# Staircase sums of the second half: blocks of A as weights, seven columns of E streamed, then transposed; three tiles take two blocks

**Profiler page.** One profiled execution on the slowest core, in us unless ns is written; L12 is line 12 of the kernel. 1 busy time (PEld: TensorE's weight loads), 2 busy tenths in 40 slices (PEclk: granted clock), 3 DMA queues, 4 the chain that ended last, 5 costly groups with the idle time before them and its releaser, 6 DMA issues.

```text
span 308.6 us, 5025 instructions
## 1 busy us (share of the span) xinstructions
PE 273.2 (89%) x1635; PEld 155.1 (50%) x1635; DVE 224.5 (73%) x363; ACT 190.1 (62%) x245; POOL 96.0 (31%) x95
## 2 busy tenths in 40 slices
PE   8793589788699999999999999999999726999994
PEld 3592337233244544544454445444444202999994
DVE  0778899999789989987985789898797710052275
ACT  2498068698899986959586788879688630000001
POOL 6501277998884644500000000066000063000000
PEclk9855556999999999999999999999999986999998
DMA  5000599707665343510000000001000053201111
GB/s 169 1 2 2 146 322 387 303 3 219 181 201 156 93 139 88 158 63 0 0 2 0 0 2 0 0 29 43 0 2 1 0 170 106 66 2 36 34 36 34
DMA packets 13940, 24.65 MB, mean 80 GB/s; under 512 B 1760, under 2 KB 8288, under 8 KB 13920
## 3 DMA queue, kind: packets, MB, share of 16 engines
q0 software_dynamic: 5632, 18.88, 19.1%
q1 hardware_dynamic: 8288, 5.50, 6.1%
HBM read 21.23 MB, written 3.15 MB: 79 GB/s over the span
## 4 chain that ended last, share of the span: by engine, by line
PE 62%; DVE 7%; ACT 6%; POOL 5%; issue 4%; DMA 4%; ACTq 1%; POOLq 0%; SPq 0%
PE ps L486 25%; PE ps L510 9%; PE ps L546 9%; PE ps L548 5%; PE ps L504 4%; POOL A L314 3%; PE ps L480 2%; PE ps L448 2%; PE ps L446 2%; PE ps L490 2%; DMA A<-adjT,perm 2%; POOL d_b L335 2%; ACT A L607 1%; ACT tmp L626 1%; DMA D<-d_b 1%
## 5 line engine op out<-in xcount | busy, mean ns | idle before, releaser
L486 PE MATMUL ps<-A,D 128*128 x372 | 86.3, 379 | 0.9 <-issue 0.2
L486 PEld LDWEIGHTS ps<-A,D 128*128 x372 | 36.2, 97 | 40.9 <-issue 10.1
L314 POOL DMA_INDIRECT A<-adjT,perm x31 | 45.5, 1468 | 28.3 <-DVE A L206 12.6
L335 POOL DMA_INDIRECT d_b<-crow,ranku x16 | 17.6, 1099 | 109.1 <-DVE crow L1014 71.0
L685 ACT ACTIVATE stage<-ps 128x1024 f32<-128x1024 f32 (+1 forms) x33 | 32.9, 997 | 25.8 <-PE ps L490 25.7
L996 DVE SCALAR_TENSOR_TENSOR stage<-ps,stage 128x1024 f32<-128x1024 f32 (+1 forms) x33 | 39.2, 1188 | 12.8 <-ACT stage L697 12.7
L546 PE MATMUL ps<-D,A 128*128 128x256 f16 x256 | 42.4, 273 | 1.0 <-DMA D<-d_b 1.0
L548 PE MATMUL ps<-D,A 128*128 128x128 f16 x256 | 42.3, 219 | 0.0
L1000 DVE SCALAR_TENSOR_TENSOR stage<-rrow,cfloor,stage 128x1024 f32<-128x1024 f32 (+1 forms) x33 | 41.3, 1252 | 1.3
L206 DVE SCALAR_TENSOR_TENSOR A<-A,ecol 128x1024 f16<-128x1024 f32 x31 | 38.8, 1277 | 1.0 <-ACT A L607 0.4
L687 ACT ACTIVATE stage<-stage,epst 128x1024 f32<-128x1024 f32 (+1 forms) x33 | 37.1, 1123 | 1.1
(11 more groups left out here) (187 smaller groups left out, 367.9 us busy)
## 6 DMA issues: line engine op xcount, KB each, us to landing
tmp<-xT SPq DMA_DIRECT2D x4, 256.0 KB, 4.1
d_xw<-stage SPq DMA_DIRECT2D x1, 1024.0 KB, 5.1
D<-d_b SPq DMA_DIRECT2D x4, 256.0 KB, 3.7
out<-crow SPq DMA_DIRECT2D x3, 256.0 KB, 2.3
A<-adjT,perm POOLq DMA_INDIRECT x31, 5.6
xws<-d_xw,perm POOLq DMA_INDIRECT x16, 3.6
d_b<-crow,ranku POOLq DMA_INDIRECT x16, 2.5
out<-crow SPq DMA_DIRECT2D x1, 128.0 KB, 1.8
```

Of the source, the lines that this page charges most:

```text
L314: nc.gpsimd.indirect_dma_start(out=raw[n], out_offset=None, in_=rows, in_offset=bass.IndirectOffsetOnAxis(ap=perm[:, 0, h, b:b + 1], axis= ...
L486: nc.tensor.matmul(num[bank + c], D[:, d, bass.ds(slot, 1), :], A[:, h, bass.ds(k, 1), a, c * W:(c + 1) * W], start=False, stop=False, ski ...
```

**Starting point.**

| | us |
|---|---|
| median of 3 runs | 309.93 (309.92 to 310.09) |
| the profiled execution | 310.36 |
| its span, first to last instruction | 308.6 |
| PE busy in the span | 273.2 (89%) |
| DVE busy | 224.5 (73%) |
| ACT busy | 190.1 (62%) |
| POOL busy | 96.0 (31%) |

**Computes.**

```python
XW = jnp.matmul(X, W)
s_col = jnp.matmul(XW, a[0, :f])
s_row = jnp.matmul(XW, a[0, f:])
Z1 = jax.nn.leaky_relu(s_row[:, None] + s_col[None, :], negative_slope=0.01)
den = jnp.exp(Z1)
num = jnp.matmul(A, den)
att = jnp.where(num != 0, den / jnp.where(num != 0, num, 1.0), 0.0)
H = jnp.matmul(A, jnp.matmul(att, XW))
# result: layernorm(x + H)
```

**Change tried.**

- The staircase sums of the first half stay (`add_sums`, now for it alone). For the second half `add_column_sums(b)` takes the eight 128 x 128 pieces of a block of A as weights and streams the seven columns of `E` that are not zero (six for the low part): 16 matmuls of 7 or 6 columns in the place of four of 512. The result stands with A's columns on the partitions, in PSUM banks 6 and 7 (`by_column`).
- ACT copies it to SBUF in two parts at the end of tile 13 (`turned`, in `crow`, f32), and PE turns it by eight transposes behind `add_num(14)` (`turn_sums`), into the same banks. From there it goes as before, with 112 rows (`SUMROWS`) in place of 128. `exp_row(1)` moves on ACT from tile 13 to tile 15.
- The tables `CAST_AT` and `SUMS_AT`: casts of two blocks at tiles 4, 6 and 8 (before: at 6), so that the last cast is at tile 11 and not 13. The sums of a block b stand up to two tiles earlier, and the last ones at tile 13, not 15.

```diff
-CAST_AT = ((1,), (2,), (3,), (4,), (5,), (6,), (7, 8), (9,), (10,), (11,), (12,), (13,), (14,), (15,))
+CAST_AT = ((1,), (2,), (3,), (4,), (5, 6), (7,), (8, 9), (10,), (11, 12), (13,), (14,), (15,))
-SUMS_AT = ((), (0,), (), (1,), (2,), (3,), (4,), (5,), (6,), (7, 8), (9,), (10,), (11,), (12,), (13, 14), (15,))
+SUMS_AT = ((), (0,), (1,), (2,), (3,), (4,), (5, 6), (7,), (8, 9), (10,), (11, 12), (13,), (14,), (15,), (), ())
+SUMROWS = 7 * NB
...
+        by_column = [ps[:, b, 0:4 * SUMROWS].rearrange("p (i b g) -> p i b g", i=4, b=NB) for b in (6, 7)]
+        turned = crow[:, 0:8 * SUMROWS].rearrange("p (c i g b) -> p c i g b", c=2, i=4, g=7)
...
+            def add_column_sums(b):
+
+                wait_lo(pe, NB + b)
+                for i in range(8):
+                    to = by_column[i // 4][:, i % 4, b, :]
+                    nc.tensor.matmul(to, A[:, 1, b, 0, i * P:(i + 1) * P], E[:, b, b:b + 6 * NB + 1:NB],
+                                     start=True, stop=False, skip_group_check=True)
+                    mm = nc.tensor.matmul(to[:, 0:6], A[:, 1, b, 1, i * P:(i + 1) * P], E[:, b, b:b + 5 * NB + 1:NB],
+                                          start=False, stop=True, skip_group_check=True)
                 if b == NB - 1:
-                    mm.then_inc(S["p_sums"], 1)
+                    mm.then_inc(S["p_columns"], 1)
+
+            def turn_sums():
+
+                for c in range(2):
+                    pe.wait_ge(S["turned"], 2)
+                    for i in range(4):
+                        mm = nc.tensor.transpose(ps[0:SUMROWS, 6 + c, i * P:(i + 1) * P], turned[:, c, i, :, :].rearrange("p g b -> p (g b)"),
+                                                 ident[:, :])
+                    mm.then_inc(S["p_sums2"], 1)
...
                     for b in SUMS_AT[t]:
-                        add_sums(NB + b)
+                        add_column_sums(b)
+                if t == NB - 2:
+                    turn_sums()
...
-                act.wait_ge(S["p_sums"], c // 2 + 1)
-                nc.scalar.copy(sums[0:R, c * W:(c + 1) * W], ps[0:R, sum_bank[c], :]).then_inc(S["sums_hi"], 1)
+                if c < 2:
+                    act.wait_ge(S["p_sums"], 1)
+                else:
+                    act.wait_ge(S["p_sums2"], c - 1)
+                nc.scalar.copy(sums[0:SUMROWS, c * W:(c + 1) * W], ps[0:SUMROWS, sum_bank[c], :]).then_inc(S["sums_hi"], 1)
...
                 if t == NB - 3:
+                    act.wait_ge(S["p_columns"], 1)
+                    act.wait_ge(S["d_z"], NS)
+                    act.wait_ge(S["w_exp"], NB)
+                    for c in range(2):
+                        nc.scalar.copy(turned[:, c, :, :, :], by_column[c].rearrange("p i b g -> p i g b")).then_inc(S["turned"], 1)
+                if t == NB - 1:
                     exp_row(1)
```

More of the change, by code:

```diff
@@ L192, in graph_attention_layernorm @@
             m_ready e_exp v d_z d_exp d_lo bias_ready w_exp w_hi w_lo num_ready
-            capped floors er sq_done ln_done exp_done num_read att_ready xw_hi xw_lo att_hi att_hi2 att_lo bt_added bt_sb bt3_sb b_t b_sb bt0_sb b_t0 b0_sb b_out
+            capped floors er sq_done ln_done exp_done num_read att_ready p_columns turned p_sums2 xw_hi xw_lo att_hi att_hi2 att_lo bt_added bt_sb bt3_sb b_t b_sb bt0_sb b_t0 b0_sb b_out
             b_lo b_in0 b_in1 b_in2 b_in3 h x_in var std y_ready stored""".split()
@@ L440, in add_sums @@
             def add_sums(n):
-                h, b = divmod(n, NB)
                 wait_lo(pe, n)
                 for c in range(2):
[L445 to L449, removed]
-                if b == NB - 1:
-                    mm.then_inc(S["p_sums"], 1)
+                    bank = sum_bank[c]
+                    nc.tensor.matmul(ps[0:R, bank, :], E[:, n, :], A[:, 0, n, 0, c * W:(c + 1) * W],
+                                     start=(n == 0), stop=False, skip_group_check=True)
+                    mm = nc.tensor.matmul(ps[0:R2, bank, :], E[:, n, 0:R2], A[:, 0, n, 1, c * W:(c + 1) * W],
+                                          start=False, stop=(n == NB - 1), skip_group_check=True)
+                if n == NB - 1:
+                    mm.then_inc(S["p_sums"], 1)
+            def add_column_sums(b):
[6 more added lines that the diff above has]
+                                          start=False, stop=True, skip_group_check=True)
+                if b == NB - 1:
+                    mm.then_inc(S["p_columns"], 1)
[6 more added lines that the diff above has]
+                    mm.then_inc(S["p_sums2"], 1)
             for n in range(NB):
@@ L479, in add_num @@
                     o = h * H + c * W
-                    nc.tensor.matmul(num[bank + c][:, 0:HW], wgt[0:R, J * P:(J + 1) * P], sums[0:R, o:o + HW],
+                    nc.tensor.matmul(num[bank + c][:, 0:HW], wgt[0:SUMROWS, J * P:(J + 1) * P], sums[0:SUMROWS, o:o + HW],
                                      start=True, stop=False, skip_group_check=True)
@@ L489, in add_num @@
                     o = h * H + c * W + HW
-                    mm = nc.tensor.matmul(num[bank + c][:, HW:W], wgt[0:R, J * P:(J + 1) * P], sums[0:R, o:o + HW],
+                    mm = nc.tensor.matmul(num[bank + c][:, HW:W], wgt[0:SUMROWS, J * P:(J + 1) * P], sums[0:SUMROWS, o:o + HW],
                                           start=False, stop=True, skip_group_check=True)
@@ L690, in _ @@
                     if t - 1 == NB:
-                        act.wait_ge(S["p_sums"], 2)
+                        act.wait_ge(S["p_columns"], 1)
                         act.wait_ge(S["lo_dve"], 2 * NB)
@@ L1003, in _ @@
                     if t == NB:
-                        dve.wait_ge(S["p_sums"], 2)
+                        dve.wait_ge(S["p_columns"], 1)
                         dve.wait_ge(S["lo_dve"], 2 * NB)
```

**Effect.** Run time went down by 0.7%.

| | before | after |
|---|---|---|
| median of 20 runs on the same chip, us | 310.28 | 308.02 (307.29 to 310.34) |
| ratio of after to before, 95% interval | | 0.993 (0.9917 to 0.9944) |
| the profiled execution | 310.36 | 308.92 |
| its span | 308.6 | 307.2 |
| last product starts | 262.11 | 260.67 |

The changed kernel is faster by 0.7%, 2.26 us. The prediction was 2.3 us less, to 307.6; it counted from 309.93, the median of 3 runs, and the 20 runs here have 310.28.

The account below looks back on a forecast made before the run. PE was taken as the bound, DVE next before tile 9. Cumulative shifts were 0.8 us later at tile 9, 1.6 earlier at tile 14, 2.3 earlier at tile 16: 309.93 - 2.3 = 307.6 us, range 306.2 to 309.8.

Parts of the forecast that it names:

- PE's prices: On PE, each small matmul takes 25 ns, so a block of 16 takes 0.40 us, against 0.86 before.
- The f32 load: On PE, add_bt's f32 weight load is no longer covered, adding 0.09 us for each tile with sums.
- a pair that waits for itself: Low part's matmul waits for the high part's on the same columns; 1.54 us per block, some 324 us; 9%.
- a floor of 70 ns: Each small matmul with its load takes 70 ns, as L377's transposes do; 7.3 us slower, 317 us; 4%.
- Rival 3: Gain eaten by 37 to 42 ns per matmul or strided copies at 2 us each; 309.4 to 310.5 us; 9%.
- rival 4: DVE does not hold tile 9, so PE gains 1.3 us there instead of losing 0.8; 305.5 us; 5%.
- Up to tile 9: First step: DVE's extra cast and residual delay the low parts of D, so tile 9 starts 0.8 us later.
- Tiles 9 to 14: Six blocks as before, now cheaper on PE; tile 14 starts 1.6 us earlier than before, at 155.06.
- Tiles 14 to 16: Tile 16 starts 10.47 us behind tile 14, 2.3 us earlier than before; PE idles 1.4 us, hiding the transposes.
- To the end: From tile 16 on, the 2.3 us shift passes through the last tiles, the scatter and the last product.
- the second step: The stretch from tile 9 to tile 14, after which tile 14 was to start 1.6 us earlier than before.

Follow-up runs that it names:

- the second profile: Profile of the changed kernel run once more without alteration, beside the experiments on their chip; median 307.89 us, ratio to the kernel before 0.9921.
- The run with the later pairs: Changed kernel with casts of two blocks at tiles 5, 8 and 11 instead of 4, 6 and 8, sums two tiles behind; 307.08 us, ratio 0.9913.
- two alterations of order: Changed kernel with two-block casts at tiles 5, 8, 11 and DVE's subtraction of second-half sums ahead of tile 14's second product; 305.76 us, ratio 0.9845.

**Why the prediction was right, point by point.**

**PE's prices.** 25 ns per small matmul was taken from L395; 26.7 was measured. A block is 0.43 us, not 0.40. The f32 load was put at 0.09 us per tile and `add_bt` takes 0.08 longer. The rivals with a pair that waits for itself (324 us) and with a floor of 70 ns (317) are out: no pair in the trace is held. Rival 3 is out by the same 26.7 ns, below its 37, and by the time of the copies (below); rival 4 by the wait at tile 9. The Trainium skill's figure for a weight load ("TensorE: Matmul & The Clock Gate", section "LDWEIGHTS (loading the stationary operand)"), 107 ns for 128 columns, is some 11% above the 96 ns that a load takes by itself here. It is no measure of the distance to the next one: load and matmul together recur every 26.7 ns.

**Up to tile 9.** Predicted was a start 0.8 us later, held by DVE's low parts of `D`. The rows of DVE and PE:

```profile
126.95 0.72 DVE L942 TENSOR_TENSOR D<-zlate,D 128x512 f16<-128x512 f32 x1
```
```profile
127.73 0.39 PE L503 MATMUL ps<-sums,wgt 112*128 112x256 f16 x2 [0.69 <-DVE D L942]
```

The engine and the instruction are the ones named. The start is 1.5 us later than in the earlier trace rows, but 0.8 of that was there at tile 2 already, which began at 88.17 against 87.36; in this execution the clock had fallen in tiles 0 and 1 (last section), and in the second profile it had not. Counted from tile 2, tile 9 is 0.7 us later (39.56 against 38.87), and 0.6 in the second profile. The run with the later pairs took this hold away and gained 0.9 us in the stretch: the step was right in its cause, and in its size to 0.2 us.

**Tiles 9 to 14.** Predicted 28.06 us, measured 28.36 (127.73 to 156.09), before 30.39. Some 0.2 of the 0.3 is the block price, six times 0.03; 0.1 is tile 9 itself, which behind its wait takes 3.15 us from its first to its last matmuls from `sums` (127.73 to 130.88), where it took 3.01 before.

**Tiles 14 to 16.** PE, ACT and DVE of the kernel after:

```profile
156.09 0.38 PE L503 MATMUL ps<-sums,wgt 112*128 112x256 f16 x2
...
159.12 1.04 PE L472 MATMUL ps<-ident,crow 128*112 128x128 f32 x8
159.99 1.88 PE L533 MATMUL ps<-stage,xws 128*128 128x512 f32 x4
...
166.66 0.39 PE L503 MATMUL ps<-sums,wgt 112*128 112x256 f16 x2 [1.33 <-DVE sums L988]
```
```profile
157.35 0.94 ACT L734 COPY crow<-ps 128x448 f32<-128x448 f32 x2
```
```profile
164.00 1.28 DVE L1034 SCALAR_TENSOR_TENSOR stage<-rrow,cfloor,stage 128x1024 f32<-128x1024 f32 x1
165.32 1.28 DVE L988 TENSOR_TENSOR sums<-ps,sums 32x512 f16<-32x512 f32 x2
```

The chain is 10.57 us (predicted 10.47, before 11.23), the idle time 1.33 (predicted 1.4). ACT's copies, whose price was only estimated since PSUM is read with a stride, took the 0.94 us of the estimate and ended at 158.29, 0.83 us ahead of the transposes. The transposes took 0.87 us and cost nothing, as the run with twice as many shows. That DVE's subtraction, behind its product, ends the chain is shown by the run that puts it first.

**To the end.** From tile 2, tile 16 is 2.0 us earlier than before (predicted 2.3), and the last product 2.25 us. The missing 0.3 at tile 16 is the 0.3 of the second step. Behind tile 16 0.25 us came back (94.01 us to the last product against 94.26). By the traces it is at tile 17, which waits for DVE's read of tile 15. DVE and PE before, and DVE after:

```profile
170.28 1.22 DVE L996 SCALAR_TENSOR_TENSOR stage<-ps,stage 128x1024 f32<-128x1024 f32 x1 [2.49 <-ACT stage L697]
```
```profile
172.03 2.76 PE L486 MATMUL ps<-A,D 128*128 x12
```
```profile
167.07 1.22 DVE L1030 SCALAR_TENSOR_TENSOR stage<-ps,stage 128x1024 f32<-128x1024 f32 x1 [0.47 <-ACT stage L725]
```

Before, the read ends at 171.50, tile 17 starts at 171.56, and its full blocks (L486) 0.47 us later. After, the read is done at 168.29, long before tile 17 starts at 170.34, and its full blocks follow after 0.22 us. No run tests this by itself. So the sum is right to 0.1 us, with two small errors of opposite sign in it: that the total is as close as that is luck, while each step is right to 0.3 us.

**What the prediction did not see** is that the tables by themselves make the kernel slower, by 3.3 us, half of it through the clock. It weighed their cost on DVE only, with the small matmuls in place; what the traces show of it there are the waits at tiles 6 and 9. Nor did it ask whether the order on DVE had to be so: 2.1 us more (by the medians; 2.3 by the stretch) were to be had by two alterations of order.

**What to carry to other kernels.**

Where a matmul has few columns that matter in the operand that is loaded as weights, exchange the operands: on this chip a weight load of 128 f16 columns and a matmul of 7 columns behind it cost 26.7 ns at full clock, and the transposes that it takes afterwards can stand in a wait, as long as there is one. Such a change only pays as far as the next engine lets it: of the some 5 us by which PE's work became shorter here (13.8 - 6.8 of sums, less 1.0 in `add_bt` and 0.9 of transposes) 2.3 reached the end, until DVE's order was changed at the two places at which PE now waited, which gave 2.1 more. Compare two traces from an anchor behind the parts that vary between executions, and test an order table without the change that it serves: here the tables alone cost 3.3 us.

**What the runs showed of the hardware that was not expected.**

**An idle time of 2.20 us brought PE's clock down, and one of 0.88 us at the same place did not.** The cost was 1.66 us between the starts of tile 16 and tile 17. In between the traces are not of one mind: 1.33 us ahead of tile 16 in the changed kernel left the clock at 1.00, and behind the wait ahead of tile 0, 1.62 to 1.67 us in all ten traces that have it, it fell in two: the run with the transposes twice, and the first profile of the changed kernel:

```profile
80.45 2.48 PE L509 MATMUL ps<-A,D 128*128 x6
```
```profile
81.00:84.00 3.00, 3.00 (x11) 1.37 (x10) 2.64 (x3) 1.66 (x3) 2.48 (x2) 0.50 0.69 197
```

Tile 0 to tile 2 took 8.19 us there, and 6.98 in the kernel before, whose clock stayed at 1.00 behind 1.67 us of idle time. In the second profile of the changed kernel it was 7.05. Why the clock fell in the one and not in the other stays open.

**Tile 0 starts at another time in each execution**, 79.6 to 82.0 us in the twelve profiles, and nothing ties it to the kernel: the kernel before with other tables has 80.04 in one and 79.63 in the other of its variants, the changed kernel 79.98 and 81.02. From the last product to the end all twelve take 46.5 or 46.6 us. Single profiles can thus differ by 2 us with no cause in the change, as much as the change is worth.
